# Causal masking of a 16-head attention moved from TensorE matmuls to VectorE and GpSimd

### What does this kernel compute?

```python
scores = (gt * scores_cross + (1.0 - gt) * scores_conv) * scale
causal = jnp.tril(jnp.ones((s, s), dtype=bool))
scores = jnp.where(causal[None, None], scores, -jnp.inf)
attn = jax.nn.softmax(scores, axis=-1)
out = jnp.einsum('bhqk,bkhd->bqhd', attn, V).reshape(b, s, H * hd)
return out @ Wo.T + bo
```

### Which lines change?

The mask matmuls of both passes are gone. In pass 1 the maximum of a diagonal block is taken by one VectorE instruction that adds a constant tile (zero, and a large negative number where the key is later) and takes the maximum, and also writes the sums to a scratch tile. In pass 2 the exponential is taken unmasked, and GpSimd then writes zeros over the later keys, in two instructions (one for each parity of key block) for each of the 7 diagonal pairs of a head; the value matmuls of a pair wait for both. GpSimd's preparation of the maxima of head h+1 (`split`) is placed between the clears of pairs 3 and 4 of head h. A constant row that gave ones to the query stack now comes from an input. The order's estimates lose the term for a diagonal.

```diff
@@ order()
-                tile[half], at = begin + SCORES(width(q, j, half), is_diag(q, j, half)), begin + ISSUE
+                tile[half], at = begin + SCORES(width(q, j, half), 0), begin + ISSUE
...
-                tile[half], at = begin + SCORES(s_width(m, qc, half), is_diag2(m, qc)), begin + ISSUE
+                tile[half], at = begin + SCORES(s_width(m, qc, half), 0), begin + ISSUE
@@ GpSimd
+                def clear_late(h, m, qc):
+
+                    pool.wait_ge(exp_done, S2_AT[h, m, qc] + 1)
+                    for half in range(2):
+                        x = PT[(PAIRS * h + m) % NPT][:, half, (2 * m + half) * P:(2 * m + half + 1) * P]
+                        nc.gpsimd.affine_select(out=x, in_=x, compare_op=ALU.is_ge, fill=0.0, base=0, pattern=[[1, P]],
+                                                channel_multiplier=-1).then_inc(cleared, 1)
+
+                split(0)
                 for h in range(NH0):
-                    split(h)
+                    for key in [key for key in DIAG2 if key[0] == h]:
+                        if key[1] == PAIRS // 2 and h + 1 < NH0:
+                            split(h + 1)
+                        clear_late(*key)
                     if RING <= h + 2 < NH0:
                         unpack(h + 2)
@@ VectorE
-                    nc.vector.tensor_reduce(mx[h % 2][:, q, 2 * j + half:2 * j + half + 1], ps[:, 0:width(q, j, half)],
-                                            AX_X, ALU.max).then_inc(p1_read, 1)
+                    most, w = mx[h % 2][:, q, 2 * j + half:2 * j + half + 1], width(q, j, half)
+                    if is_diag(q, j, half):
+                        d = LATE.index(slot)
+                        if d >= 2:
+                            dve.wait_ge(p1_read, LATE[d - 2] + 1)
+                        nc.vector.tensor_tensor_reduce(masked[d % 2][:, 0:w], ps[:, 0:w], late[:, T0 - w:], 1.0, -3e38, ALU.add, ALU.max,
+                                                       most).then_inc(p1_read, 1)
+                    else:
+                        nc.vector.tensor_reduce(most, ps[:, 0:w], AX_X, ALU.max).then_inc(p1_read, 1)
@@ TensorE, pass 1
-                    ps, w, diag = PS[:, P1B + slot % P1_RING], width(q, j, half), is_diag(q, j, half)
-                    if diag:
-                        for part in range(2):
-                            nc.tensor.matmul(ps[:, w - P:w], core.lower2[tile(half, HALF), part], core.above2[tile(half, HALF), part],
-                                             start=(part == 0), stop=True, skip_group_check=True)
+                    ps, w = PS[:, P1B + slot % P1_RING], width(q, j, half)
@@ TensorE, pass 2
-                    if diag:
-                        for part in range(2):
-                            nc.tensor.matmul(ps[:, 0:P], core.lower2[tile(half, HALF), part], core.below2[tile(half, HALF), part],
-                                             start=(part == 0), stop=True, skip_group_check=True)
@@ TensorE, values
                     pe.wait_ge(exp_done, S2_AT[h, m, 3] + 1)
+                    if half == 0:
+                        wait(pe, cleared, N_CLEARED[h, m])
```

More of the change, by code:

```diff
@@ L612, in constants @@
         spread = lambda ap: ap.rearrange("r (e c) -> r e c", c=P)
-        pads = pad_row[:].bitcast(F32).rearrange("r (e two c) -> r two e c", two=2, c=P)[:, half]
+        pads = pad_row[0:1, :].bitcast(F32).rearrange("r (e two c) -> r two e c", two=2, c=P)[:, half]
         ones, done = one_rows[:].bitcast(F32), self.rows_in[p]
@@ L616, in constants @@
         queue.dma_start(self.KS[p][at + STK:at + AUG, :].bitcast(F32), ones).then_inc(done, 16)
-        queue.dma_start(self.QS[p][at + PAD_ROW:at + STK, :].bitcast(F32).rearrange("o (a c) -> o a c", a=2), ones).then_inc(done, 16)
+        queue.dma_start(self.QS[p][at + PAD_ROW:at + STK, :].bitcast(F32), pad_row[1:2, :].bitcast(F32)).then_inc(done, 16)
 def attn0_project(core, H, VV, W, pad_row, one_rows, stacks):
@@ L641, in attn0_project @@
         wq, wk, wv, bq, bk, gate, wc, wm = (W.buf[n] for n in "wq wk wv bq bk gate wc wm".split())
-        pad = sb("pad", [1, S])
+        pad = sb("pad", [2, S])
         g = sb("g", [P, DC])
@@ L799, in attn0_scores @@
     nc, io, PS = core.nc, core.io, core.PS
-    names = "neg_clear vu mx_set p1_read neg coarse part m_sb exp_done pv_done o_sb"
-    neg_clear, vu, mx_set, p1_read, neg_s, coarse_s, part_s, m_sb, exp_done, pv_done, o_sb = (
+    names = "neg_clear vu mx_set p1_read neg coarse part m_sb exp_done cleared pv_done o_sb"
+    neg_clear, vu, mx_set, p1_read, neg_s, coarse_s, part_s, m_sb, exp_done, cleared, pv_done, o_sb = (
         core.sem("a0s_" + n) for n in names.split())
@@ L843, in attn0_scores @@
     S2_AT = {key: x for x, key in enumerate(S2)}
+    DIAG2 = [key for key in S2 if is_diag2(*key[1:])]
+    N_CLEARED = {(h, m): 2 * sum(key[:2] <= (h, m) for key in DIAG2) for h in range(NH0) for m in range(PAIRS)}
     def order():
@@ L936, in attn0_scores @@
     P1_DONE = {key: sum(tile_of(k) == tile_of(key) for k in P1[:slot + 1]) for slot, key in enumerate(P1)}
+    LATE = [slot for slot, key in enumerate(P1) if len(key) > 1 and is_diag(*key[1:])]
     P1_FIRST = {h: next(key for key in P1 if key[0] == h and len(key) > 1) for h in range(NH0)}
@@ L950, in attn0_scores @@
         O = [sb(f"O{b}", [P, T0]) for b in range(2)]
+        late = sb("late", [P, T0])
+        masked = [sb(f"masked{b}", [P, T0]) for b in range(2)]
         with nc.Block() as block:
@@ L1016, in _ @@
                     nc.vector.memset(mparts[b][:], 0.0).then_inc(neg_clear, 1)
-                dve.wait_ge(mx_set, 2)
+                nc.vector.memset(late[:], 0.0).then_inc(mx_set, 1)
+                dve.wait_ge(mx_set, 3)
+                nc.vector.tensor_scalar(late[:, T0 - P:], core.mask[:, ABOVE], -BIG, None, ALU.mult).then_inc(mx_set, 1)
+                dve.wait_ge(mx_set, 4)
                 dve.wait_ge(neg_clear, 2)
@@ L1078, in pass1 @@
                     wait(pe, p1_read, slot - P1_RING + 1)
-                    ps, w, diag = PS[:, P1B + slot % P1_RING], width(q, j, half), is_diag(q, j, half)
-                    if diag:
-                        for part in range(2):
-                            nc.tensor.matmul(ps[:, w - P:w], core.lower2[tile(half, HALF), part], core.above2[tile(half, HALF), part],
-                                             start=(part == 0), stop=True, skip_group_check=True)
+                    ps, w = PS[:, P1B + slot % P1_RING], width(q, j, half)
                     nc.tensor.matmul(ps[:, 0:w], QS[h % RING][tile(half, STK), q * P:(q + 1) * P],
                                      KS[h % RING][tile(half, STK), j * T0:j * T0 + w],
-                                     start=not diag, stop=True, skip_group_check=diag).then_inc(p1_ps[half], 1)
+                                     start=True, stop=True).then_inc(p1_ps[half], 1)
                 def turn(h):
@@ L1099, in pass2 @@
                     wait(pe, exp_done, x - 1)
-                    diag = is_diag2(m, qc)
                     lo = (qc + 1) * T0 - s_width(m, qc, half)
                     ps = PS[:, SB + 2 * (x % 2) + half, lo - qc * T0:T0]
-                    if diag:
-                        for part in range(2):
-                            nc.tensor.matmul(ps[:, 0:P], core.lower2[tile(half, HALF), part], core.below2[tile(half, HALF), part],
-                                             start=(part == 0), stop=True, skip_group_check=True)
                     nc.tensor.matmul(ps, KS[h % RING][tile(half, AUG), m * P:(m + 1) * P],
                                      QS[h % RING][tile(half, AUG), lo:(qc + 1) * T0],
-                                     start=not diag, stop=True, skip_group_check=diag).then_inc(s_ps[half], 1)
+                                     start=True, stop=True).then_inc(s_ps[half], 1)
                 def values(h, kt):
@@ L2426, in program @@
                 VV = st.enter_context(nc.sbuf_tensor("VV", [P, NBLK, NH0, HD0 + 1], F32))
-                pad_row = st.enter_context(nc.sbuf_tensor("pad_row", [1, S], F32R))
+                pad_row = st.enter_context(nc.sbuf_tensor("pad_row", [2, S], F32R))
                 one_rows = st.enter_context(nc.sbuf_tensor("one_rows", [AUG - STK, S // 2], F32R))
@@ L2503, in stretch_constants @@
     window = np.array([newest(j) for j in range(NJ)])[None] - STRIDE * np.arange(P)[:, None]
-    return {"pad_keys": np.where(pad, np.float32(-BIG), np.float32(0))[None],
+    return {"pad_keys": np.where(pad, np.float32([[-BIG], [0]]), np.float32([[0], [1]])),
             "valid": (window >= S - end).astype(np.float32),
```

### What does the profiler show before the change?

One profiled execution on the slowest core, in us unless ns is written; L12 is line 12 of the kernel. 1 busy time (PEld: TensorE's weight loads), 2 busy tenths in 40 slices (PEclk: granted clock), 3 DMA queues, 4 the chain that ended last, 5 costly groups with the idle time before them and its releaser, 6 DMA issues. The chain is left out here.

```text
span 1739.7 us, 31643 instructions; the slowest of 8 cores (1710.5 to 1739.7 us)
## 1 busy us (share of the span) xinstructions
PE 1491.8 (86%) x13148; PEld 1051.2 (60%) x13148; DVE 952.7 (55%) x1920; ACT 661.4 (38%) x1267; POOL 30.3 (2%) x98
## 2 busy tenths in 40 slices
PE   6744999999999966999999999887883899688987
PEld 2632444444444353899988999755881455575547
DVE  5444788887878325944449444475113464456436
ACT  3410666665666713211101111266331354424443
POOL 2100000000000000000000000000000000000000
PEclk9865899998999968999999999998996798899788
DMA  5342012111120021212102211020884000300010
GB/s 174 109 163 66 24 42 58 49 47 45 51 52 17 8 90 36 67 61 61 55 26 77 61 49 48 20 57 2 208 203 125 0 1 1 103 0 1 1 51 16
DMA packets 86723, 101.16 MB, mean 58 GB/s; under 512 B 13552, under 2 KB 70288, under 8 KB 84915
## 3 DMA queue, kind: packets, MB, share of 16 engines
q1 hardware_dynamic: 81756, 97.39, 19.5%
q10 hardware_dynamic: 4856, 2.27, 0.5%
HBM read 85.75 MB, written 13.20 MB: 57 GB/s over the span
## 5 line engine op out<-in xcount | busy, mean ns | idle before, releaser
L1029 DVE TENSOR_REDUCE a0s_mx<-PS 128x1 f32<-128x512 f32 (+3 forms) x688 | 350.4, 564 | 102.7 <-PE PS L1084 95.8
L1059 ACT ACTIVATE a0s_PT<-PS 128x1024 f32<-128x1024 f32 (+1 forms) x208 | 201.4, 993 | 144.4 <-PE PS L1107 140.2
L1084 PE MATMUL PS<-a0s_KS,a0s_QS 49*128 49x512 f32 (+3 forms) x688 | 220.3, 437 | 24.3 <-PEq L650 22.1
L1123 PE MATMUL PS<-a0s_PT,a0s_VU 128*17 128x384 f32 (+3 forms) x1856 | 194.6, 435 | 0.6 <-ACT a0s_PT L1059 0.6
L1107 PE MATMUL PS<-a0s_QS,a0s_KS 51*128 51x512 f32 (+3 forms) x640 | 165.6, 424 | 27.1 <-DMA a0s_QS<-a0s_mrow 25.2
L1084 PEld LDWEIGHTS PS<-a0s_KS,a0s_QS 49*128 49x128 f32 x688 | 117.2, 203 | 95.1 <-DVE a0s_mx L1029 56.1
L1364 PE MATMUL PS<-f_B,f_w_hi 128*128 128x424 f32 x384 | 138.5, 361 | 22.3 <-DVE f_B L529 13.9
L1405 ACT ACTIVATE f_tmp<-PS,f_sh 128x424 f32<-128x424 f32 x64 | 39.3, 615 | 258.6 <-PE PS L1366 258.6
L1365 PE MATMUL PS<-f_B,f_w_hi 128*128 128x424 f32 x384 | 137.2, 357 | 0.0
L1366 PE MATMUL PS<-f_B,f_w_lo 128*128 128x424 f32 x384 | 137.1, 357 | 0.0
L1365 PE MATMUL PS<-f_A,f_w_hi 128*128 128x424 f32 x320 | 113.4, 354 | 0.0
(11 more groups left out here) (257 smaller groups left out, 2427.1 us busy)
## 6 DMA issues: line engine op xcount, KB each, us to landing
strip<-kpad SPq DMA_DIRECT2D x32, 600.0 KB, 6.3
f_raw<-in_h SPq DMA_DIRECT2D x32, 512.0 KB, 3.5
qk_parts<-a0p_parts SPq DMA_DIRECT2D x16, 512.0 KB, 4.7
a0s_QS<-qk_parts SPq DMA_DIRECT2D x30, 256.0 KB
a0s_KS<-qk_parts SPq DMA_DIRECT2D x90, 64.0 KB
f_raw<-in_w SPq DMA_DIRECT2D x16, 256.0 KB, 2.7
a0s_QS<-qk_parts SPq DMA_DIRECT2D x30, 128.0 KB
a_wqkv<-in_wqkv SPq DMA_DIRECT2D x2, 1536.0 KB
```

What stands on the lines that cost most here:

```text
L1029: nc.vector.tensor_reduce(mx[h % 2][:, q, 2 * j + half:2 * j + half + 1], ps[:, 0:width(q, j, half)], AX_X, ALU.max).then_inc(p1_read, 1)
L1059: nc.scalar.activation(pt[:, :, lo:(qc + 1) * T0], PS[:, at:at + 2, lo - qc * T0:T0], ACT.Exp).then_inc(exp_done, 1)
L1084: nc.tensor.matmul(ps[:, 0:w], QS[h % RING][tile(half, STK), q * P:(q + 1) * P], KS[h % RING][tile(half, STK), j * T0:j * T0 + w], start=n ...
L1123: mm = nc.tensor.matmul(PS[32 * g:32 * g + HD0 + 1, OB, i0 * P:T0], VU[h % RING][:, kt], probs[:, g, i0:], start=(kt == 0), stop=(kt >= ends),
```

### How fast was the old version?

| what | us |
|---|---|
| profiled execution, device time | 1741.44 |
| its span, first to last instruction, slowest core | 1739.7 |
| spans of the 8 cores | 1710.5 to 1739.7 |
| first and last start of the maxima of pass 1 (slowest core) | 117.8 and 581.4 |
| busy in the stretch 300 to 400 us: PE / DVE / ACT / POOL | 96.64 / 78.77 / 61.26 / 3.69 |
| PE / DVE / ACT / POOL busy over the span | 1491.8 / 952.7 / 661.4 / 30.3 |
| mean granted TensorE clock, 300 to 400 us | 0.96 of full |
| mean granted TensorE clock, 100 to 150 us | 0.50 of full |

### What happened to the run time?

Slower: a run takes 6.5% more time than it did.

The changed kernel takes 1856.15 us against 1746.26 us: 1.0647 times the time before, 95% interval 1.0538 to 1.0756. It is 6.5% slower, where 1740 us had been forecast. The kernel before has a fourth run here, so its median is 1746.26 us and no longer 1753.28.

The account below looks back on a forecast made before the run. The first layer's attention was taken as bound in turn by VectorE's maxima and TensorE's single order, tied by three score banks. Sum: 1753 - 25 (masks) + 7 (maxima) + 5 (clears) = 1740 us, range 1712 to 1766, 8 times in 10.

Parts of the forecast that it names:

- GpSimd itself, with under 10 us of work per head, is not a bound.: GpSimd in the first layer's attention: under 10 us of work per head, so it was not expected to bind.
- the slower side: Clears and next head's maxima share GpSimd's queue, TensorE stands at last pairs' values, slower VectorE instruction; about 1795 us, chance 0.06.
- The clear costs 0.3 us per head, pairs 0 to 5 hide it.: GpSimd's clear between exponential and values: some 0.8 us, hidden except for pairs 6 and 7; counted as 5 us.
- Half of the 2.8 us of mask matmuls per head is won, 22 us.: TensorE without mask matmuls: at most 2.8 us per head, half taken as won, 1.4 us per head, some 22 us.
- The new VectorE instruction is 62 ns longer at 512 columns, 14 us in all, half of it visible.: 14 of VectorE's 43 maxima per head take a second operand: 0.9 us per head, 7 us of 14 showing.
- Faster early on, where the clock is 0.50.: Early on, at clock 0.50, the masks cost double, so removing them wins a few us more.
- within 2%: Forecast outcome for the whole kernel: a small gain inside 2%, chance 0.77.

### Why was the prediction wrong?

**Main cause.** The new clears and the preparation of the next head's maxima (the split) share GpSimd's one queue, with the split ahead of the clear of pair 4. The split waits for the last pass 1 score of the next head, and the changed estimates had moved the value matmuls of pair 4 close behind that score (8 steps of TensorE instead of 17). So TensorE was empty for about 1.5 us once per head, and behind the stop its granted clock fell from 2.4 to 1.2 GHz for 20 to 24 us; mean 0.69 over 200 to 600 us, against 0.95. A head took 35.2 us instead of 27.8, and the kernel 6.5% longer. Moving the split behind the clears of pairs 4 and 5, one line (below: the later split), brought 1.0647 down to 1.0060 (1.0000 to 1.0120) of the time before.

**How much is the clock, how much the stop.** With the late clear kept, but TensorE's gap in front of it filled with 14 matmuls on zeros, the kernel took 1783.59 us, ratio 1.0257: 3.9 of the 6.5 points, about 68 us, are the halved clock (the ratio 1.0647 is known to about one point, 1.0257 to half a point). Against the later split (1.0060) another 2.0 points, about 34 us, come with the late clear. The waiting itself, 1.5 us for each of 15 heads, is an estimated 22 us of them; what the other 12 are was not separated. The rest is 0.6 of a point, at the edge of what was measured.

**The stop and the work around it.** With the mask matmuls put back as dead work (the score matmul overwrites what they wrote) the stop was 1.1 us and did not bring the clock down behind it (1792.19 us, mean clock 0.91). With no stop the missing masks did not bring it down either: mean clock 0.93 with all masks and clears deleted from the kernel before (ratio 1.0042), 0.90 with the later split. So the missing matmuls alone were not enough, and neither was the stop with the denser work around it. But that stop was also the shorter one, and whether its length or the denser work kept the clock up was not separated. Nor do the costs simply add: with the dead masks in place, the later split changed the ratio only from 1.0278 to 1.0271.

The Trainium skill, page "TensorE: Matmul & The Clock Gate", section "A second HAM failure mode: psum-queue depth-cycling", tells of a kernel in which short idles of TensorE between groups of matmuls were frequent enough to make the clock swing. By that account a short stop can cost more than its length. This trace agrees, though its stop comes only once in 35 us: 1.5 us of stop, 20 to 24 us at half clock.

Point by point:

- *"GpSimd itself, with under 10 us of work per head, is not a bound."* This is the step that failed. Its work was forecast right (14 clears of 0.292 us, 4.1 us per head, and 12.6% of the stretch from 200 to 600 us busy), but a queue binds by what stands at its head, not by its busy time: it stood 5.2 us per head for VectorE's maxima, with clears of finished exponentials behind. The prediction named a shared queue for the slower side, but only as a wait at the values of the last two pairs, 1795 us with a slower VectorE instruction added, and a chance of 0.06 (its 3 us per head on 1740 us would give 1788); it did not trace the split against the values of pair 4, and it had no clock in it.
- *The clear costs 0.3 us per head, pairs 0 to 5 hide it.* Right for pairs 1 to 3 and, once the split is out of the way, for all: with the later split TensorE waits for no clear. Pairs 4 and 5 were those that stopped it.
- *Half of the 2.8 us of mask matmuls per head is won, 22 us.* Missed. With the masks deleted from the kernel before and nothing put in their place it took 1754.09 us, ratio 1.0042 (0.9976 to 1.0109); a head took 27.9 us, as before (27.8). VectorE's wait for scores stayed at 65.2 us (64.1 before). The price of a pair had been read about right (at most 0.10 us; 0.08 us in the changed kernel with the later split), the share of it on the path not: in that order next to nothing. In the changed kernel with the later split, mask matmuls put back as dead work cost 2.2 us per head (30.1 against 27.9). The low stretches of the clock also grew, from 37 to 55 us of 400; whether this took back part of the gain was not separated.
- *The new VectorE instruction is 62 ns longer at 512 columns, 14 us in all, half of it visible.* The size was a little low and its place another: the instruction takes 686 ns like the old maximum (688), but a read of the accumulator of 83 ns comes behind it, 224 times, 18.6 us in all. Little of it shows: a head takes 27.9 us in the kernel before without any masks, and 27.9 us in the changed kernel with TensorE's order of before, where VectorE and GpSimd do all their new work. The forecast had 12 us for it, 0.75 us per head. (The two ratios, 1.0042 and 1.0073, are too uncertain to tell 12 us.)
- *Faster early on, where the clock is 0.50.* Nothing of it showed: the maxima of the first head are ready for GpSimd at 142.59 us, and were at 141.17 before.

So apart from the stop the change would have been what the forecast called "within 2%", at 1.006 rather than 0.993: no gain was measured, and its costs were too small to tell.

The rows of VectorE's new instruction and of the old one in the changed kernel (line, operation, tiles, shape, count, busy us, mean ns, idle before):

```profile
L1057 DVE TENSOR_REDUCE a0s_mx<-PS 128x1 f32<-128x512 f32 x288 | 192.3, 688 | 95.9 <-PE PS L1107 95.3
L1054 DVE CUSTOM_DVE_ANT_0 a0s_masked<-PS,a0s_late 128x512 f32<-128x512 f32 x64 | 43.9, 686 | 13.5 <-PE PS L1107 13.5
L1054 DVE DVE_READ_ACCUMULATOR2_ANT a0s_mx<- 128x1 f32 x224 | 18.6, 83 | 0.0
```

### What carries over to other kernels?

When work goes to an idle engine, list what else is in that engine's queue and what each entry waits for: an entry that waits for a late result holds back all behind it, however low the busy share. When a kernel's order is computed from estimates, a changed estimate is a change of its own; compare the distance between producer and consumer in both orders. And price a stop of TensorE not by its length alone but by the clock behind it: look at the granted clock in single microseconds, and test with filler matmuls in the gap, which here told the 68 us of the clock from the 34 us of the late clear.

### What did the runs show of the hardware?

- A stop of 1.1 us with the mask matmuls around it (18 matmuls in each of the two microseconds behind it; 17 and 12 behind the stop of 1.5 us) left the clock at 2.4 GHz.
- A maximum with a second operand from SBUF, 128x512 f32, took VectorE 686 ns, as the plain maximum did (688), and 83 ns for the accumulator read behind it.
- Deleting all 896 small mask matmuls (448 in each pass) changed no time that could be measured, in a kernel where TensorE is busy 97% of the stretch.
